# A recurrence matrix in two f16 parts instead of three bf16 parts, with other products between the high and the low ones

### Which function is being tuned?

```python
def step(carry, xs):
    r, state = carry
    qt, kt, vt = xs
    r = decay * r + kt * vt
    retained = (qt * r).reshape(B, D)
    inp = retained @ Wi.T + bi
    gate = sigmoid(inp @ Wg.T + bg)
    blended = gate * state + (1.0 - gate) * inp
    state = tanh(blended @ A.T + inp @ Bm.T)
    out = state @ Wo.T + bo
    return ((r, state), out)
...
x = x + xattn(layernorm(x), ctx, ctx, ...)     # the scan of step
x = x + ffn(layernorm(x), w_gate, w_up, w_down)
# ffn: down(silu(gate(x)) * up(x)); weights rounded to -1, 0, 1 times a scale,
# activations to 8 bit integers times a scale for each row
```

### Which lines change?

A is held as two f16 parts. So that they fit the range of f16, A is multiplied by a power of two; it is worked out on the chip from the exponent bits of the sum over partitions of the largest |A| of each. The terms `Bm` and `A/2` of the same PSUM bank are multiplied by a matching factor (on ScalarE, at the start), and tanh takes the factor away again with its `scale`. Both parts of A now meet both parts of the state, 8 and 8 products. Between them stand products of other stages which stood behind the low ones: blocks of the up product in steps 0, 1 and 7, one of the four blocks of the gate product in step 2 and of the `Bm` product in step 3, blocks of the down product in steps 4, 5 and 6. In step 1 VectorE normalises before the third multiplication of up; a small copy (`stats_seen`) goes.

```diff
-KEPT_UNIT = 4096.0
-A_PARTS = 3
+A_PARTS = 2
+A_TOP, KEPT_TOP = 14, 12
+KEPT_UNIT = 2.0 ** KEPT_TOP
...
-DOWN_BLOCKS = ((), (0,), (1,), (), (2, 3, 4, 5, 6, 7))
+DOWN_BETWEEN = ((), (), (), (), (0,), (5,), (6, 7))
+DOWN_BEHIND = ((), (), (), (), (1, 2, 3, 4))
...
-        a_part = [sb(f"a_part{n}", [P, KB, DIM], BF16) for n in range(A_PARTS)]
+        a_part = [sb(f"a_part{n}", [P, KB, DIM], F16) for n in range(A_PARTS)]
...
+            def scale_weights():                                  # ScalarE
+                act.wait_ge(attn_w[2], 16)
+                act.wait_ge(z_factored, 1)
+                nc.scalar.activation(bm_sb[:, :, :], bm_sb[:, :, :], ACT.Copy,
+                                     scale=z_factor[:, 0:1]).then_inc(bm_scaled, 1)
+                act.wait_ge(attn_w[3], 16)
+                act.wait_ge(half_factored, 1)
+                nc.scalar.activation(a_half[:, :, :], a_sb[:, :, :], ACT.Copy,
+                                     scale=half_factor[:, 0:1]).then_inc(a_halved, 1)
...
-                        nc.scalar.activation(state[b][:, :, s, :], z[b][:, :, s, :],
-                                             ACT.Tanh).then_inc(state_done[s], 1)
+                        nc.scalar.activation(state[b][:, :, s, :], z[b][:, :, s, :], ACT.Tanh,
+                                             scale=z_unit[:, 0:1]).then_inc(state_done[s], 1)
...
+            def scale_of_a():                                     # VectorE, ahead of split_a
+                nc.vector.tensor_reduce(a_tops[:, :], a_sb[:, :, :].rearrange("p k n -> p (k n)"), AX.X, ALU.max,
+                                        apply_absolute_value=True).then_inc(a_topped, 1)
+                dve.wait_ge(a_totalled, 1)                        # TensorE sums a_tops over partitions
+                nc.vector.tensor_scalar(a_sum[:, :], down_bank[:, SUM_COLUMN:SUM_COLUMN + 1], SUM_LOW, SUM_HIGH, ...
+                nc.vector.tensor_scalar(a_power[:, :], a_sum[:, :].bitcast(I32), EXPONENT_BITS, None, ...
+                nc.vector.tensor_scalar(z_factor[:, :].bitcast(I32), a_power[:, :], -1.0, ...
+                nc.vector.tensor_scalar(z_unit[:, :], a_power[:, :].bitcast(F32), 2.0 ** -(A_TOP + KEPT_TOP), None, ...
+                nc.vector.tensor_scalar(a_factor[:, :], z_factor[:, :], 1.0 / KEPT_UNIT, None, ...
+                nc.vector.tensor_scalar(half_factor[:, :], z_factor[:, :], 0.5, None, ...
...
-                    if s == 1 and active(h_tile):
-                        max_part(h_tile, 1)
-                        up_quarter(h_tile, 2)
-                    if s == 1 and active(next_tile):
-                        normalise(next_tile)
+                    if s == 1:
+                        if active(h_tile):
+                            max_part(h_tile, 1)
+                        if active(next_tile):
+                            normalise(next_tile)
+                        if active(h_tile):
+                            up_quarter(h_tile, 2)
...
-                            nc.vector.tensor_copy(stats_seen[:, :], stats2[:, 0:1])
...
+                def between(s):
+                    if s == 0 and active(h_tile):
+                        after(pe, up_done[3], h_tile, 1)
+                        inner_block(wup_q, u_bank[1], 1, 0)
+                    if s == 1 and active(h_tile):
+                        inner_block(wup_q, u_bank[1], 1, 1).then_inc(u_done[1], 1)
+                    if s == 2 and active(front_tile):
+                        after(pe, inp_done, front_tile)
+                        product(gate_ps, wg_sb, inp, wg_done, BLOCKS[:1])
+                    if s == 3 and active(front_tile):
+                        after(pe, x2_done, back_tile)
+                        into_z(1 - b, bm_sb, inp, bm_done, True, BLOCKS[:1])
+                    if s < len(DOWN_BETWEEN) and active(last_tile):
+                        down_part(last_tile, DOWN_BETWEEN[s])
+                    if s == 7 and active(back_tile):
+                        after(pe, up_done[1], back_tile, 1)
+                        inner_block(wup_q, u_bank[0], 0, 0)
...
                         after(pe, hi_done[s], now)
-                        step_products(now, s, kept_hi, A_PARTS)
+                        step_products(now, s, kept_hi)
+                    between(s)
+                    if active(now):
                         after(pe, lo_done[s], now)
-                        step_products(now, s, kept_lo, A_PARTS - 1).then_inc(z_done[s], 1)
+                        step_products(now, s, kept_lo).then_inc(z_done[s], 1)
```

More of the change, by code:

```diff
@@ L8 @@
 F16 = mybir.dt.float16
+I32 = mybir.dt.int32
 ALU = mybir.AluOpType
@@ L24 @@
 QMAX = 127.0
-KEPT_UNIT = 4096.0
-A_PARTS = 3
+A_PARTS = 2
+A_TOP, KEPT_TOP = 14, 12
+KEPT_UNIT = 2.0 ** KEPT_TOP
+EXPONENT_BITS, EXPONENT_ONE = 0x7F800000, 1 << 23
+SUM_LOW, SUM_HIGH = 2.0 ** -40, 2.0 ** 100
+SUM_COLUMN = 8
 MAX_PARTS = ((0,), (1,), (2, 3))
@@ L78, in gated_recurrence_ffn @@
         wdown_q = w_q[2][:, :].rearrange("p (j n) -> p j n", j=JB)
+        a_tops, a_sum, z_factor, a_factor, half_factor, z_unit = (
+            sb(n, [P, 1]) for n in ("a_tops", "a_sum", "z_factor", "a_factor", "half_factor", "z_unit"))
+        a_power = sb("a_power", [P, 1], I32)
         abs_junk = sb("abs_junk", [P, INNER])
@@ L106, in gated_recurrence_ffn @@
         x2 = pair("x2", [P, DIM])
-        stats_seen = sb("stats_seen", [P, 1])
         stats2, mv2, var2, rstd2 = sb("stats2", [P, 6]), sb("mv2", [P, 2]), sb("var2", [P, 1]), sb("rstd2", [P, 1])
@@ L151, in gated_recurrence_ffn @@
         a_scaled, a_part_done, a_rest_done = sem("a_scaled"), sem("a_part_done"), sem("a_rest_done")
-        a_halved, bg_halved = sem("a_halved"), sem("bg_halved")
+        a_topped, a_totalled, a_summed, a_powered, z_factored, a_factored, half_factored, z_unit_done = (
+            sem(n) for n in ("a_topped", "a_totalled", "a_summed", "a_powered", "z_factored", "a_factored",
+                             "half_factored", "z_unit_done"))
+        a_halved, bm_scaled, bg_halved = sem("a_halved"), sem("bm_scaled"), sem("bg_halved")
         w_summed, w_totalled, w_joined, w_meaned, w_scaled, w_rounded, w_clamped, w_ready = (
@@ L349, in phase @@
                         after(act, z_done[s], now)
-                        nc.scalar.activation(state[b][:, :, s, :], z[b][:, :, s, :],
-                                             ACT.Tanh).then_inc(state_done[s], 1)
+                        if p == 0 and s == 0:
+                            act.wait_ge(z_unit_done, 1)
+                        nc.scalar.activation(state[b][:, :, s, :], z[b][:, :, s, :], ACT.Tanh,
+                                             scale=z_unit[:, 0:1]).then_inc(state_done[s], 1)
                     if (p, s) in SUM_AT:
@@ L370, in phase @@
                                                  scale=0.5).then_inc(bg_halved, 1)
+                            scale_weights()
                     if s == 2 and active(norm_tile):
@@ L434, in set_up @@
                 dve.wait_ge(state_zero, 2)
+            def scale_of_a():
+                dve.wait_ge(attn_w[3], 16)
+                nc.vector.tensor_reduce(a_tops[:, :], a_sb[:, :, :].rearrange("p k n -> p (k n)"), AX.X, ALU.max,
+                                        apply_absolute_value=True).then_inc(a_topped, 1)
+                dve.wait_ge(a_totalled, 1)
+                nc.vector.tensor_scalar(a_sum[:, :], down_bank[:, SUM_COLUMN:SUM_COLUMN + 1], SUM_LOW, SUM_HIGH,
+                                        ALU.max, ALU.min).then_inc(a_summed, 1)
+                dve.wait_ge(a_summed, 1)
+                nc.vector.tensor_scalar(a_power[:, :], a_sum[:, :].bitcast(I32), EXPONENT_BITS, None,
+                                        ALU.bitwise_and).then_inc(a_powered, 1)
+                dve.wait_ge(a_powered, 1)
+                nc.vector.tensor_scalar(z_factor[:, :].bitcast(I32), a_power[:, :], -1.0,
+                                        float((2 * 127 + A_TOP + KEPT_TOP) * EXPONENT_ONE), ALU.mult,
+                                        ALU.add).then_inc(z_factored, 1)
+                nc.vector.tensor_scalar(z_unit[:, :], a_power[:, :].bitcast(F32), 2.0 ** -(A_TOP + KEPT_TOP), None,
+                                        ALU.mult).then_inc(z_unit_done, 1)
+                dve.wait_ge(z_factored, 1)
+                nc.vector.tensor_scalar(a_factor[:, :], z_factor[:, :], 1.0 / KEPT_UNIT, None,
+                                        ALU.mult).then_inc(a_factored, 1)
+                nc.vector.tensor_scalar(half_factor[:, :], z_factor[:, :], 0.5, None,
+                                        ALU.mult).then_inc(half_factored, 1)
             def split_a():
-                dve.wait_ge(attn_w[3], 16)
-                nc.vector.tensor_scalar(a_rest[0][:, :, :], a_sb[:, :, :], 1.0 / KEPT_UNIT, None,
+                dve.wait_ge(a_factored, 1)
+                nc.vector.tensor_scalar(a_rest[0][:, :, :], a_sb[:, :, :], a_factor[:, :], None,
```

(46 more changed lines are left out.)

### Where does the old version spend its time?

The page is one execution under the profiler, slowest core; times in us unless marked ns, Lnnn a source line. Parts: engine busy times, 40 slices in busy tenths (PEclk is TensorE's granted clock), DMA queues, the critical chain, the costliest instruction groups (busy, mean ns, idle before and its releaser), DMA issues. The chain is left out here.

```text
span 443.8 us, 18540 instructions
## 1 busy us (share of the span) xinstructions
PE 416.4 (94%) x7174; PEld 362.1 (82%) x7174; DVE 351.6 (79%) x1377; ACT 232.0 (52%) x629; POOL 194.8 (44%) x586
## 2 busy tenths in 40 slices
PE   2789999999999999999999999999999999999864
PEld 1788788898898888888898888898898888898632
DVE  4676878889888888889888888889888888877563
ACT  2565455555555555555555555555545555555432
POOL 2234544545445544545445544545445544444310
PEclk9958999999999999999999999999999999999786
DMA  7711101111011111111011111111011111000000
GB/s 233 290 37 38 37 4 49 51 51 35 27 41 51 51 50 50 49 51 32 28 45 49 50 49 52 49 51 38 27 39 49 51 49 52 26 27 26 14 13 24
DMA packets 20247, 22.55 MB, mean 51 GB/s; under 512 B 2624, under 2 KB 19136, under 8 KB 19776
## 3 DMA queue, kind: packets, MB, share of 16 engines
q1 hardware_dynamic: 19584, 20.33, 14.9%
q10 hardware_dynamic: 576, 1.05, 0.7%
HBM read 17.17 MB, written 4.19 MB: 48 GB/s over the span
## 5 line engine op out<-in xcount | busy, mean ns | idle before, releaser
L350 ACT ACTIVATE state<-z_bank 128x32 f32<-128x32 f32 x256 | 50.6, 198 | 176.8 <-PE z_bank L678 172.8
L678 PEld LDWEIGHTS z_bank<-kept_hi,a_part 128*128 128x128 bf16 x3072 | 110.1, 96 | 32.0 <-DVE kept_hi L478 23.2
L678 PE MATMUL z_bank<-kept_hi,a_part 128*128 128x16 f16 x3072 | 115.6, 170 | 5.5 <-DVE kept_hi L478 5.4
L209 POOL TENSOR_TENSOR kept<-state,scaled_gate 128x32 f32<-128x32 f32 x192 | 51.0, 265 | 141.6 <-ACT state L350 136.3
L678 PE MATMUL z_bank<-kept_lo,a_part 128*128 128x16 f16 x2048 | 89.8, 170 | 1.6 <-POOL kept_lo L213 1.3
L489 DVE TENSOR_TENSOR h<-h,u_bank 128x256 f32<-128x256 f32 x128 | 53.2, 417 | 39.3 <-PE u_bank L683 38.9
L678 PEld LDWEIGHTS z_bank<-kept_lo,a_part 128*128 128x128 bf16 x2048 | 69.4, 96 | 3.4 <-POOL kept_lo L213 1.9
L478 DVE TENSOR_TENSOR kept_hi<-state,scaled_gate 128x32 f16<-128x32 f32 x256 | 48.1, 188 | 25.1 <-ACT state L350 18.1
L213 POOL TENSOR_TENSOR kept_lo<-kept,kept_hi 128x32 f16<-128x32 f32 x192 | 51.5, 268 | 37.1 <-DVE kept_hi L478 24.8
L498 DVE TENSOR_REDUCE h_max<-h 128x1 f32<-128x256 f32 (+1 forms) x96 | 48.6, 506 | 1.5 <-issue 0.3
L337 ACT ACTIVATE h<-g_bank,gu_step 128x512 f32<-128x512 f32 x64 | 44.0, 688 | 10.4 <-PE g_bank L683 10.2
(11 more groups left out here) (80 smaller groups left out, 710.3 us busy)
## 6 DMA issues: line engine op xcount, KB each, us to landing
x_in<-x SPq DMA_DIRECT2D x32, 128.0 KB, 2.2
ctx_in<-ctx_t SPq DMA_DIRECT2D x32, 128.0 KB, 2.3
x_res<-x SPq DMA_DIRECT2D x32, 128.0 KB, 2.2
out<-x_out SPq DMA_DIRECT2D x32, 128.0 KB, 1.7
w_f<-w_gate SPq DMA_DIRECT2D x1, 1024.0 KB, 5.2
w_f<-w_up SPq DMA_DIRECT2D x1, 1024.0 KB, 7.2
w_f<-w_down SPq DMA_DIRECT2D x1, 1024.0 KB, 9.2
wg_sb<-wg ACTq DMA_DIRECT2D x1, 256.0 KB, 3.5
```

What stands on the lines that cost most here:

```text
L209: ops.tensor_tensor(kept[:, :, :], state_before(eng, tile, s), scaled_gate[tile % 2][:, :, s, :], ALU.mult).then_inc(kept_done[s], 1)
L350: nc.scalar.activation(state[b][:, :, s, :], z[b][:, :, s, :], ACT.Tanh).then_inc(state_done[s], 1)
L678: last = nc.tensor.matmul(z[tile % 2][:, n, s, :], a_part[part][:, k, n * P:(n + 1) * P], kept_part[:, k, :], start=False, stop=True, skip ...
```

### How fast was the old version?

| | |
|---|---|
| time, median of 3 runs | 446.36 us (445.68 to 447.1) |
| profiled execution: its own time, its span | 445.62 us, 443.8 us |
| TensorE matmul busy | 416.4 us (94%), 7174 instructions |
| TensorE weight load busy (overlaps) | 362.1 us (82%) |
| VectorE busy | 351.6 us (79%) |
| ScalarE, GpSimd busy | 232.0 us (52%), 194.8 us (44%) |
| high products, all 3072 | 115.6 us busy |
| low products, all 2048 | 89.8 us busy |

### What was predicted before the run?

The prediction took TensorE to bound the steady phases: 446.4 us - 26 for dropped products + 3.5 for the chain and scale search = 424 us, a little less where gaps close; it predicted 423 us, range 414 to 433.

### Did it help?

New time over old: 0.9885, so faster.

The kernel after takes 441.62 us (median of 4 runs, 440.75 to 441.86) where the kernel before takes 446.73 us (445.68 to 447.29): a ratio of 0.9885, with a 95% interval of 0.9861 to 0.9909. That is 5.1 us less, where 23 us were predicted.

What follows compares the result with a forecast made beforehand.

Steps and rivals of the forecast that it cites:

- TensorE work that goes comes off the end: Steady phases: TensorE is the limit, so dropping four of 12 high products a step saves 26 us over 32 phases.
- The price of 25 ns for each: High and low products in each step: about 25 ns each, so four are 0.10 us a step, 0.8 us a phase.
- the wait at 213.15: 12 high products need 0.39 instead of 0.31 us, the low part being made only at 213.24; moved products cover this.
- busy for 12.40 of 12.40 us: Steady stretch of the kernel before: TensorE busy throughout at clock 1.00, VectorE 10.46 us, so TensorE is the limit.
- 0.3 us from the start of the tanh to that of the next high part: Step chain of tanh, multiply and next high products: a 0.3 us term in its sum of about 1.3 us.
- The chain was put at 1.3 us: Low products to next low products: 0.4 + 0.3 + 0.35 + 0.3 us, against about 1.2 us TensorE work left in step 4.
- The charge of 0.1 us a phase for the chain: Taking products from behind the low ones shortens the chain's cover: 0.1 us a phase, 3 us in all.
- Moving products adds no work.: Products moved between high and low ones add no work and cover the wait for the low part.
- f16 weights cost what bf16 ones do: Weights of the products with A: f16 expected to cost the same as bf16, though the rows cannot show it.
- the clock did not fall: Strongest way to slower: new gaps lower the clock, six phases at about 18 us, some 455 us; slower in all 0.04.
- The 0.5 us for the scale search: Start of the kernel: the serial scale search is charged 0.5 us.
- together 3 predicted: Charge for the shortened cover of the tanh chain when products move: 0.1 us a phase, 3 us in all.

### Why was the prediction wrong?

**The main cause.** The change makes TensorE's work shorter, but a step takes the longest of three things: TensorE's work from low products to low products, the step chain (tanh, high part, low part, products), and VectorE's run between two high parts. The change lengthened the chain with a slower tanh and put work into steps that TensorE limits. With the tanh's scale as a constant alone, the kernel took 434.7 instead of 441.6 us; with all products in their old places alone, 434.2 us; with both, 428.3 us, which is 18 us below before. So the column and the places together took back about 13 us of an 18 us gain.

- **"TensorE work that goes comes off the end": 26 us.** This step failed first. Leaving the four products out of the kernel before, and nothing else, gave 9.9 us. The price of 25 ns for each was right: a group of high products went from 0.31 to 0.21 us. But TensorE was not the limit in every step. From tanh to tanh, steps 1, 3 and 6 got about 0.10 us shorter and steps 4 and 7 about 0.05, steps 0 and 2 stayed as they were, and step 5 became 0.09 us longer, since VectorE, busy with other work, now began its high part 0.12 instead of 0.04 us after the tanh had ended. Steps 0 and 5 had hung on the chain through the tanh before: slowing the tanh alone by 0.09 us made each of them 0.08 us longer. Step 2 had hung on VectorE, as the trace of the kernel before shows:

```profile
202.29 0.27 PE L697 MATMUL down_bank<-w_q,hq_t 128*128 128x256 bf16 x1
202.40 0.45 PE L678 MATMUL z_bank<-kept_hi,a_part 128*128 128x16 f16 x12
...
212.01 0.20 ACT L350 ACTIVATE state<-z_bank 128x32 f32<-128x32 f32 x1 [0.88 <-PE z_bank L678]
...
212.91 0.18 DVE L478 TENSOR_TENSOR kept_hi<-state,scaled_gate 128x32 f16<-128x32 f32 x1
212.91 0.27 PE L697 MATMUL down_bank<-w_q,hq_t 128*128 128x256 bf16 x1
...
213.15 0.46 PE L678 MATMUL z_bank<-kept_hi,a_part 128*128 128x16 f16 x12
```

A down block is followed by high products 0.11 us later where nothing is missing (202.29 to 202.40), but 0.24 us later in step 2 (212.91 to 213.15), because the high part was begun only at 212.91, 0.70 us after the tanh had ended. The prediction had seen the wait at 213.15 and took it for one that the moved products would cover. That TensorE was shown busy for 12.40 of 12.40 us did not prove it the limit, since modelled ends of matmuls cover such waits.

- **The tanh was left at its old time.** The prediction took 0.3 us from the start of the tanh to that of the next high part, from the rows of the kernel before, and did not price the scale read from SBUF. It measured 198 to 287 ns. On the kernel before this alone cost 7.3 us (446.4 to 453.6), in the changed kernel up to 6.9.
- **The chain was put at 1.3 us.** Where TensorE waits for it, between the low products of steps 7 and 0, it measured 1.48 us with the slower tanh (all products in their old places) and 1.39 without it (the kernel before with 8 high products). The charge of 0.1 us a phase for the chain was too small: the column alone cost about 0.2 us a phase.
- **"Moving products adds no work."** The move costs 7.4 us in all. Two down blocks in step 6, where TensorE never waits, cost 5.9 us: putting them back into steps 4 and 5, which wait anyway, took 441.6 to 435.8 us. The up block of step 7 costs another 1.9. The cut gate and `Bm` products also became longer (0.97 to 1.06 us each), but making them whole gave only 2.5 us, since the blocks then lengthened the next steps.
- **What was overlooked on the other side.** The VectorE edits, to which the prediction gave nothing, took 6.7 us off the kernel before by themselves (446.7 to 440.0), because step 2 had been held by VectorE and not by TensorE. With the moved up blocks they are worth only 2.3 us.
- **Right:** f16 weights cost what bf16 ones do (428.3 us with f16 parts, 428.8 us with bf16 parts and otherwise the same order of work), and the clock did not fall. The 0.5 us for the scale search was not needed: the first high product starts at 18.41 us, before the change at 18.63.

The balance, in the order in which it was measured: 446.7 us, 9.9 less by the products (26 predicted), then 8.0 less by the VectorE edits (nothing predicted), 5.4 more by the slower tanh and 7.4 more by the places (together 3 predicted), 441.6 us. In another order the shares differ, as the 6.7 us of the VectorE edits by themselves show. That the kernel without the two losses comes near the predicted 423 us is in part luck: the products gave far less than was reckoned, and the VectorE edits made up half of it.

### What carries over to other kernels?

When engines hand a recurrence to each other, write down for each step the work of the busiest engine, the length of the chain and the run of every in-order engine between two links; only the longest of them counts, and a block moved by one place changes which step it belongs to. Price each instruction on the chain again when its operands change, even if it stays the same operation. An engine shown as busy all the time may still be waiting: compare the starts of its instructions with the same group elsewhere.

### What did the runs show of the hardware?

- A f32 product that follows the 128x16 products starts dearer: the output product took 0.946 us behind them and 0.860 behind a 128x512 bf16 block; a gate product cut in two, each behind such short products, took 1.06 us, and the whole one, which starts behind them only once, 0.97. That the first f32 weight load (199 ns) is hidden by a long product and not by 25 ns ones would explain it; it was not measured by itself.
- f16 weights of 128x128 load like bf16 ones, 97 and 96 ns, and f32 ones in 199 ns. The Trainium skill (page "TensorE: Matmul & The Clock Gate", section "Weight-path perf modes — Fast Weight Load (FWL) and DoubleRow") gives the fast load of 128 weights to every type but f32. The trace agrees in that f16 and bf16 load alike, in half the time of f32.
